# Eight graphs in a loop of pairs, or written out from the first to the last

## The chip, the cores and the metric

The kernel runs on one core of a Trainium2 chip. TensorE (PE) multiplies, VectorE (DVE) and ScalarE (ACT) do elementwise work, GpSimd (POOL) takes reciprocal square roots and adds a bias, and SyncE (SP) issues the DMAs. Each engine works through its own list of instructions in order and waits on semaphores for the others. The metric is the device time of one execution in microseconds (us); the times before are 3911.29, 3911.43 and 3912.75 us, with the median 3911.43.

## The reference

Eight independent graphs of 1024 nodes with 256 features and a 0/1 adjacency matrix each go through six attention passes; three of them are followed by a feed-forward layer. Cut to what matters:

```python
# one attention pass: scores from two vectors, masked softmax, weighted sum
e = leaky_relu(s_i[:, :, None] + s_j[:, None, :], 0.2)
att = softmax(where(adj, e, -big))               # passes 0 to 4 over columns, pass 5 over rows
h = att @ features
# the chain for each of the 8 graphs
x = layernorm(x + elu(attention_0(x)))           # features = x @ W0
for l in range(3):                               # 256 -> 1024 -> 256
    h = layernorm(y + attention(y)) * g1 + beta1
    y = layernorm(h + gelu(h @ W1[l] + b1[l]) @ W2[l] + b2[l]) * g2 + beta2
x = layernorm(x + y)
x = layernorm(x + elu(attention_4(x)))
x = layernorm(x + leaky_relu(attention_5(x)))    # features = x @ W3
```

## The kernel before

**Tiles and slots.** A pass over a graph is 16 tiles: eight blocks of 128 nodes times two halves of 512. For an attention tile PE puts mask and row term into a PSUM bank of `vu` (L1014, L1019), DVE makes the score `xt` (L1465), ACT makes the exponential `p32` (L1181, L1185 in pass 5), and PE contracts it with the features into `acc` in eight matmuls with eight weight loads (L1040; L1063 in pass 5). For a feed-forward tile PE makes the hidden values (L1077) from `W1` in two fp16 parts, `w1h` and `w1l`, ACT does the gelu, PE contracts with `w2` (L1090). `vu` has two banks and `p32` four buffers, and PE issues a tile's first products one to three tiles ahead of the contraction.

Two graphs, 0 and 1 of a pair, alternate. `SLOTS` has twelve slots a pair: 0 and 1 hold attention 0 of graph 0 and of graph 1, slots 2 to 7 an attention pass and a feed-forward pass each (layers 0, 1, 2), 8 and 9 attention 4, 10 and 11 attention 5. Slot 0, 1 and 8 to 11 have 16 tiles, the others 32.

**Written order.** All that is not a tile is a step with a place in `PLAN`: `"D12 A10"` puts the DVE part after tile 12 of the slot and the ACT part after tile 10. `foreground(k)` are the steps of the graph whose tiles run, `background(k)` those of the other graph, which is finished and made ready meanwhile: "mask" (DVE turns a block of adjacency, loaded by SP into one of two buffers of `adj_sb`, into a byte mask, L1240), "maskT" (transposed on PE and copied by ACT), "tr" and "proj" (transpose and projection), "split", "rows", "t", "s8", "max", "row_term", "rr" and "mean" (the softmax bound), "take" (DVE empties `acc`; the next pass's first contraction waits for it by `chunk_free`), "stats" and "norm". "l3", "l3_sum" and the last "stats" and "norm" finish a graph: ACT copies `acc` (L1170), DVE does L1448, L1452, L1338, L1354, and SP stores.

**Two programs.** `emit(False, 0, 0)` is run once after the setup. It loads graph 0, makes its masks and all that its first pass needs, and in between takes `W1` of the three layers apart: SP loads a layer's 1 MB into `x_cur`, ACT writes the high half (L1129), DVE the low half (L1413), SP stores both in DRAM (`w_split`, L857). The adjacency is loaded in pairs of blocks between these transfers. Then `nc.Fori` runs `emit(True, ...)` four times, a pair of graphs each. Its slot 0 carries the whole preparation of graph 1, masks at D0 to D7; SP issues x of graph 1 and then its adjacency at the start of the body. Slot 7 makes the masks of the next pair's graph 0 at D24 to D31, and slot 11 makes the rest of its preparation; in the last iteration both are done for graph 0 of the first pair, and not used. After slot 11 comes the "tail": the finish of graph 1, its store, a barrier, the clearing of the semaphores, the branch. At each layer SP reloads `w1h`, `w1l` and `w2` (L873, L874) once the graphs' last feed-forward pass has been contracted.

## Time and profile before

| | us |
|---|---|
| median of three runs | 3911.43 |
| profiled execution, device time | 3912.43 |
| its span in the trace | 3910.8 |

```profile
span 3910.8 us, 47827 instructions
PE 3422.5 (88%) x16332; PEld 2461.9 (63%) x16520; DVE 2714.3 (69%) x8324; ACT 1368.2 (35%) x2385; POOL 291.2 (7%) x214
...
PE   2789999998689999998867999999876899999986
...
DVE  2587676786567767778648767678765877667865
...
PEclk9899999999899999999989999999998999999998
```

The first two lines are the span with the number of instructions, and for each engine (PEld is the weight load of PE) the time busy, its share of the span and the instructions. The lines of digits cut the span into 40 equal slices, each digit the busy share in tenths; in the last of them it is the granted clock of TensorE. The span is 1.6 us shorter than the device time of the same execution.

### The profile page before, as it was taken

The page shows a single profiled execution, that of the slowest core. Times are in us where ns is not written, and L with a number is a line of the kernel's source. Part 1 is how long each engine was busy: PE and PEld are TensorE (multiplying, and loading weights), DVE is VectorE, ACT ScalarE, POOL GpSimd, SP SyncE. Part 2 cuts the span into 40 slices and gives each one's busy share as a digit, 9 for nine tenths or more (in the row PEclk, how much of TensorE's full clock was granted, in tenths as well). Part 3 has the DMA queues.
Part 4 walks back from the last instruction along what each step waited for, and adds up shares of the span by engine and source line. Part 5 has one row for each costly group of instructions (what it writes and reads, how often), then busy time and mean ns, then how long its engine had stood idle before and what let it go on. Part 6 is the DMA issues. An engine that isn't in the chain of part 4 may idle for free. (4 is left out here: it accounts for less than half of the span.)

```text
span 3910.8 us, 47827 instructions
## 1 busy us (share of the span) xinstructions
PE 3422.5 (88%) x16332; PEld 2461.9 (63%) x16520; DVE 2714.3 (69%) x8324; ACT 1368.2 (35%) x2385; POOL 291.2 (7%) x214
## 2 busy tenths in 40 slices
PE   2789999998689999998867999999876899999986
PEld 1466766666466777666645677666654667766665
DVE  2587676786567767778648767678765877667865
ACT  2333333334343333333433333333443333333344
POOL 0001100100000101010000001011000001101000
PEclk9899999999899999999989999999998999999998
DMA  4200000010110000010020000001002000000101
GB/s 158 76 1 1 22 1 33 1 33 9 51 50 1 1 22 14 20 33 1 22 87 1 1 22 1 33 1 33 1 22 87 1 1 22 1 33 1 33 1 33
DMA packets 52866, 94.14 MB, mean 24 GB/s; under 512 B 5984, under 2 KB 38144, under 8 KB 52608
## 3 DMA queue, kind: packets, MB, share of 16 engines
q1 hardware_dynamic: 52608, 90.89, 7.0%
q8 instruction: 139, 2.28, 0.2%
q14 instruction: 119, 0.97, 0.1%
HBM read 79.35 MB, written 11.53 MB: 23 GB/s over the span
## 5 line engine op out<-in xcount | busy, mean ns | idle before, releaser
L1040 PE MATMUL acc<-feat,p 128*128 128x258 f32 x4096 | 1017.6, 395 | 36.8 <-DVE e L1386 20.3
L1040 PEld LDWEIGHTS acc<-feat,p 128*128 128x128 f32 x4096 | 804.5, 198 | 204.8 <-issue 51.7
L1465 DVE SCALAR_TENSOR_TENSOR xt<-s_row,n8t,vu 128x512 f32<-128x512 f32 x768 | 561.3, 746 | 456.1 <-PE vu L1019 227.5
L1181 ACT ACTIVATE p<-xt,st 128x512 f32<-128x512 f32 x640 | 454.2, 723 | 1136.3 <-DVE xt L1465 1126.9
L1090 PE MATMUL acc<-w,p 128*128 128x256 f32 x3072 | 726.6, 379 | 6.8 <-DVE x_cur L1382 5.3
L1090 PEld LDWEIGHTS acc<-w,p 128*128 128x128 f32 x3072 | 582.6, 190 | 117.1 <-issue 9.0
L1293 DVE CUSTOM_DVE_ANT_0 junk<-t_row,mask 128x512 bf16<-128x512 f32 x656 | 412.6, 688 | 184.5 <-ACT t_row L1148 184.0
L1014 PE MATMUL vu<-maskT,ident_big 128*128 128x512 fp8e4 x768 | 301.7, 393 | 185.4 <-DVE xt L1465 108.5
L1202 POOL TENSOR_TENSOR rstd<-vare,neg_half 128x4 f32<-128x4 f32 x160 | 178.5, 1116 | 3504.7 <-DVE vare L1344 3504.7
L1190 ACT ACTIVATE p<-vu,b1c 128x512 f32<-128x512 f32 x384 | 262.6, 684 | 305.7 <-PE vu L1077 304.0
L1063 PE MATMUL acc<-feat,p 128*128 128x256 f32 x1024 | 260.7, 401 | 48.5 <-DVE feat L1404 38.8
L1077 PE MATMUL vu<-yTh,w1h 128*128 128x512 f16 x768 | 292.3, 381 | 7.0 <-issue 7.0
L1077 PE MATMUL vu<-yTh,w1l 128*128 128x512 f16 x768 | 291.0, 379 | 0.0
L1077 PE MATMUL vu<-yTl,w1h 128*128 128x512 f16 x768 | 291.0, 379 | 0.0
L1063 PEld LDWEIGHTS acc<-feat,p 128*128 128x128 f32 x1024 | 202.5, 201 | 99.5 <-DVE feat L1404 47.8
L1040 PE MATMUL acc<-x_in,p 128*128 128x258 f32 x1024 | 243.6, 382 | 7.4 <-DVE x_cur L1382 4.5
L1014 PEld LDWEIGHTS vu<-maskT,ident_big 128*128 128x128 bf16 x768 | 75.5, 98 | 261.0 <-DVE xt L1465 143.4
L1019 PE MATMUL vu<-rowr,pick_r 128*128 128x512 bf16 x580 | 229.4, 395 | 0.0
L1040 PEld LDWEIGHTS acc<-x_in,p 128*128 128x128 f32 x1024 | 192.6, 190 | 43.5 <-issue 11.9
L1185 ACT ACTIVATE p<-xt,cbias,keep 128x512 f32<-128x512 f32 x128 | 104.3, 815 | 163.3 <-DVE xt L1465 163.3
L927 PE MATMUL misc<-wg,yT 128*128 128x258 f32 x544 | 134.0, 388 | 17.3 <-ACT maskT L1121 12.9
L1359 DVE SCALAR_TENSOR_TENSOR x_cur<-x_cur,mv,ln_const 128x256 f32<-128x256 f32 x192 | 130.0, 738 | 26.9 <-POOL rstd L1202 26.9
(147 smaller groups left out, 3634.5 us busy)
## 6 DMA issues: line engine op xcount, KB each, us to landing
adj_sb<-in_adj_dram SPq DMA_DIRECT2D x72, 512.0 KB, 4.3
w<-in_L_gnn_W_dram SPq DMA_DIRECT2D x12, 1024.0 KB, 8.2
x_in<-in_x_dram SPq DMA_DIRECT2D x9, 1024.0 KB, 6.0
out_dram<-x_cur SPq DMA_DIRECT2D x16, 512.0 KB, 2.9
w1h<-w_split SPq DMA_DIRECT2D x12, 512.0 KB, 3.3
w1l<-w_split SPq DMA_DIRECT2D x12, 512.0 KB, 4.3
x_cur<-in_L_gnn_W_dram SPq DMA_DIRECT2D x3, 1024.0 KB, 10.2
w_split<-yTh SPq DMA_DIRECT2D x2, 512.0 KB, 2.6
```

Source lines behind the costliest of these rows:

```text
L927: last = pe.matmul(misc[:, c % 2, 0:R], yT[:, fc, c * P:(c + 1) * P], wg[:, w, fc, :], start=(fc == 0), stop=(fc == DC - 1))
L1014: pe.matmul(vu[:, T % 2, :], ident_big[:, :], maskT[g][:, j * N + half * HALF:j * N + (half + 1) * HALF], start=True, stop=False)
L1019: pe.matmul(vu[:, T % 2, :], pick_r[:, :], rowr[g][:, half * HALF:(half + 1) * HALF], start=False, stop=True).then_inc(v_ps, 1)
L1040: last = pe.matmul(acc[:, c, 0:R], p32[:, s, c * P:(c + 1) * P], moving(g, a)[:, j, :], start=(j == 0), stop=(j == NC - 1 and a not in (0, ...
L1063: last = pe.matmul(dst, p32[:, s, c * P:(c + 1) * P], feat[g][:, j, 0:D], start=(j == 0 and ic % 2 == 0), stop=(j == NC - 1), skip_group_c ...
L1077: last = pe.matmul(vu[:, T % 2, :], wt[:, fc, k * P:(k + 1) * P], y[:, fc, half * HALF:(half + 1) * HALF], start=(fc == 0 and i == 0), sto ...
L1090: last = pe.matmul(acc[:, c, 0:D], p32[:, s, c * P:(c + 1) * P], w2[:, k, :], start=(k == 0), stop=(k == KC - 1))
L1181: act.activation(p32[:, s, :], xt[:, A % RING, :], ACT.Exp, bias=t_j).then_inc(p_made, 1)
L1190: act.activation(p32[:, s, :], vu[:, T % 2, :], ACT.Gelu, bias=bias, scale=1.0 / WSCALE).then_inc(p_made, 1)
L1202: pool.tensor_tensor(rstd[:, cs], vare[:, cs], neg_half[:, cs], ALU.pow).then_inc(rstd_made, 1)
L1293: lag(dve.tensor_tensor_reduce(junk[:, c % 2, :], t_row[:, half * HALF:(half + 1) * HALF], m[:, col:col + HALF], 1.0, -3e38, ALU.subtract, ...
L1465: dve.scalar_tensor_tensor(out=xt[:, A % RING, :], in0=s8_row[g][:, half * HALF:(half + 1) * HALF], scalar=n8t[g][:, j:j + 1], in1=vu[:, T ...
```

## The change

`GRAPHS = 8`, and `SLOTS` runs over four pairs, 48 slots in all; there is one `emit()`, without `nc.Fori`, the barrier behind each pair and the clearing of semaphores. Graph numbers run to 7, buffers and semaphores are used again by parity, and the waits have constants. The cut diff:

```diff
+GRAPHS = 8
-SLOTS = [(g, passes) for passes in ROUNDS for g in range(2)]
+PAIR = [(g, passes) for passes in ROUNDS for g in range(2)]
+SLOTS = [(b + g, passes) for b in range(0, GRAPHS, 2) for g, passes in PAIR]
...
     "slot_10": [
...
         ("rr", (5,), "A15 P13"),
+        ("mask>", (0,), "D7.5"),
+        ("mask>", (1,), "D8"),
+        ("mask>", (2,), "D8.5"),
+        ("mask>", (3,), "D9"),
+        ("mask>", (4,), "D9.5"),
+        ("mask>", (5,), "D10"),
+        ("mask>", (6,), "D10.5"),
+        ("mask>", (7,), "D12"),
...
+    "weights_first": [
+        ("weight", (0, 1), "D4 A4"),
+    ],
+
+    "weights_next": [
+        ("weight", ("{l}", 1), "D1 A1"),
+    ],
...
-        steps.append(((step.rstrip(">"), NEXT if ahead else g, *(fill(x) for x in rest)),
-                      {p[0]: float(p[1:]) for p in places.split()}))
+        graph = g + 2 if step.endswith(">") else g
+        if graph < GRAPHS:
+            steps.append(((step.rstrip(">"), graph, *(fill(x) for x in rest)), {p[0]: float(p[1:]) for p in places.split()}))
...
 def background(k):
-    g = 1 - SLOTS[k][0]
+    pair, k = divmod(k, len(PAIR))
+    g = 2 * pair + 1 - PAIR[k][0]
     if 3 <= k <= 6:
-        return planned("slots_3_to_6", g, a=(k - 1) // 2 + 1, l=(k - 3) // 2)
-    if k == len(SLOTS) - 1:
-        return [((s[0], NEXT if s[0] in AHEAD else g, *s[2:]), at_) for s, at_ in planned("slot_11", g)]
-    return planned(f"slot_{k}", g)
+        weights = planned("weights_next", g, l=k // 2 - 1) if pair == 0 and k in (4, 6) else []
+        return weights + planned("slots_3_to_6", g, a=(k - 1) // 2 + 1, l=(k - 3) // 2)
+    if k == 0 and pair == 0:
+        return planned("slot_0", g)
+    if k in (0, len(PAIR) - 1):
+        g = g if k else g - 2
+        ahead = [((s[0], g + 2, *s[2:]) if s[0] in AHEAD else s, at_) for s, at_ in planned("slot_11", g)]
+        return [(s, at_) for s, at_ in ahead if s[1] < GRAPHS]
+    steps = planned(f"slot_{k}", g)
+    if pair == 0 and k == 1:
+        steps += planned("weights_first", g)
+    return steps
...
+                    def load_x(g):
+                        if g >= 2:
+                            sp_.wait_ge(r3_made, at(r3_made, "scale", g - 2, NC - 1))
+                            sp_.wait_ge(x_loaded[g % 2], 16 * (g // 2))
...
+                    def split_weights(l):
+                        if l == 0:
+                            sp_.wait_ge(mask_made, at(mask_made, "mask", 1, NC - 1))
+                        else:
+                            sp_.wait_ge(w_lo, l)
+                            store_halves(l - 1)
+                        sp_.dma_start(stage_w.rearrange("p (c d) -> p c d", c=DC),
+                                      W1[l].rearrange("(c p) d -> p c d", p=P)).then_inc(w_in, 16)
+                        if l >= 1:
+                            sp_.wait_ge(tile_done, TILES * (pass_index(1, "ffn", l - 1) + 1))
+                        load_second(l)
+                        if l == LAYERS - 1:
+                            sp_.wait_ge(w_lo, LAYERS)
+                            store_halves(l)
...
+                    load_x(0)
+                    load_adj(0)
+                    load_x(1)
+                    load_adj(1)
+                    split_weights(0)
+                    for g in range(0, GRAPHS, 2):
+                        for l in range(1, LAYERS):
+                            split_weights(l) if g == 0 else load_weights(g, l)
+                        if g + 2 < GRAPHS:
+                            load_adj(g + 2)
+                            load_weights(g + 2, 0)
+                            load_adj(g + 3)
+                            load_x(g + 2)
+                        store_graph(g)
+                        if g + 2 < GRAPHS:
+                            load_x(g + 3)
+                        store_graph(g + 1)
...
                         if name == "weight":
...
+                            l, k = rest
+                            act.wait_ge(w_in, 16 * at(w_hi, "weight", g, l, k))
+                            if l >= 1:
+                                act.wait_ge(tile_done, TILES * (pass_index(1, "ffn", l - 1) + 1))
+                                act.wait_ge(w_out, 32 * l)
+                            act.activation(halves_of(k)[0], stage_w, ACT.Copy, scale=WSCALE).then_inc(w_hi, 1)
```

So `W1` is loaded into `adj_sb` and split straight into `w1h` and `w1l`, in slots 1, 4 and 6 of the first pair, and the halves are stored for the later pairs; the preparation of graph 0 ahead of the first tile stays. In slot 0 of pairs 1 to 3 the background is the list "slot_11": the finish of the previous pair's odd graph (at D3 to D7), and the preparation of this pair's odd graph, whose masks were made in slot 10 of the previous pair. In the last pair no step is done for a graph after the eighth. `yTh` and `yTl` become views of `yT`. The feed-forward product itself is the same in both kernels: three fp16 matmuls, L1077.

## Rows read from the trace of the kernel before

**Rows 1.** Windows by stage: stretch, length, busy time of the engines, PE clock.

```profile
core 0: us, PE busy (x) PEld busy (x) DVE busy (x) ACT busy (x) POOL busy (x), PEclk, DMA share, GB/s
29.60:116.50 86.90, 29.70 (x148) 18.43 (x148) 26.51 (x69) 25.77 (x49) 0.00 (x0) 0.92 0.36 133
116.50:126.17 9.67, 1.98 (x7) 0.57 (x9) 2.56 (x4) 1.15 (x2) 0.00 (x0) 0.81 0.66 218
...
920.74:979.03 58.29, 48.35 (x223) 36.48 (x226) 36.70 (x118) 24.91 (x63) 1.01 (x1) 0.97 0.06 19
979.03:1046.93 67.90, 57.15 (x296) 42.05 (x300) 38.29 (x122) 32.03 (x74) 2.02 (x2) 0.92 0.05 16
1046.93:1073.86 26.93, 3.10 (x7) 0.70 (x9) 13.47 (x33) 3.22 (x6) 3.15 (x2) 0.58 0.36 120
1073.86:1147.84 73.98, 60.99 (x321) 44.77 (x324) 43.40 (x124) 31.64 (x64) 1.38 (x1) 0.95 0.22 72
1290.83:1380.55 89.72, 88.53 (x424) 63.69 (x428) 63.44 (x199) 30.78 (x46) 9.08 (x6) 1.00 0.00 1
3552.07:3655.92 103.85, 95.64 (x436) 66.66 (x440) 80.60 (x256) 30.82 (x47) 11.46 (x8) 0.97 0.10 31
3825.74:3893.60 67.86, 57.12 (x296) 42.04 (x300) 38.27 (x122) 32.04 (x74) 2.01 (x2) 0.92 0.05 16
3893.60:3910.80 17.20, 0.04 (x1) 0.00 (x0) 11.38 (x30) 2.07 (x4) 3.16 (x2) 0.62 0.18 61
```

**Rows 2.** Timeline of the preparation: start, duration, engine, line; idle time in brackets.

```profile
37.57 0.69 DVE L1240 TENSOR_SCALAR mask<-adj_sb 128x1024 uint8<-128x1024 int32 x1 [8.14 <-DMA adj_sb<-in_adj_dram]
...
50.91 2.29 DVE L1413 SCALAR_TENSOR_TENSOR yTl<-x_cur,yTh 128x2048 f16<-128x2048 f32 x1 [3.72 <-ACT yTh L1129]
...
79.28 0.69 DVE L1240 TENSOR_SCALAR mask<-adj_sb 128x1024 uint8<-128x1024 int32 x1 [0.54 <-DMA adj_sb<-in_adj_dram]
...
81.78 1.91 ACT L1129 ACTIVATE yTh<-x_cur 128x2048 f16<-128x2048 f32 x1
```

**Rows 3.** Timeline of the first slot's start.

```profile
116.75 0.81 PE L1014 MATMUL vu<-maskT,ident_big 128*128 128x512 fp8e4 x2 [1.70 <-PEq L770]
...
124.36 0.69 DVE L1240 TENSOR_SCALAR mask<-adj_sb 128x1024 uint8<-128x1024 int32 x1 [6.23 <-DMA adj_sb<-in_adj_dram]
```

**Rows 4.** Timeline of the seam between the first and the second pair.

```profile
1064.43 0.40 SPq L842 DMA_DIRECT2D x_in<-in_x_dram  x1
...
1067.77 0.61 PE L1014 MATMUL vu<-maskT,ident_big 128*128 128x512 fp8e4 x1 [20.84 <-issue]
```

**Rows 5.** Timeline, DVE, from slot 3 into slot 4 of the first pair.

```profile
427.91 0.75 DVE L1465 SCALAR_TENSOR_TENSOR xt<-s_row,n8t,vu 128x512 f32<-128x512 f32 x1 [1.41 <-PE vu L1019]
430.12 0.75 DVE L1465 SCALAR_TENSOR_TENSOR xt<-s_row,n8t,vu 128x512 f32<-128x512 f32 x1 [1.47 <-PE vu L1019]
431.85 0.76 DVE L1380 TENSOR_TENSOR feat<-acc,x_cur 128x256 f32<-128x256 f32 x2 [0.98 <-PE acc L1090]
```

**Rows 6.** Timeline, PE, slot 11 of the first pair.

```profile
1033.34 3.78 PE L1063 MATMUL acc<-feat,p 128*128 128x256 f32 x8 [5.16 <-DVE feat L1404]
```

**Rows 7.** Timeline, DVE, in slot 10 of the second pair.

```profile
1891.00 0.75 DVE L1465 SCALAR_TENSOR_TENSOR xt<-s_row,n8t,vu 128x512 f32<-128x512 f32 x1 [2.74 <-PE vu L1019]
...
1896.89 0.75 DVE L1465 SCALAR_TENSOR_TENSOR xt<-s_row,n8t,vu 128x512 f32<-128x512 f32 x1 [4.49 <-remote]
1901.60 0.69 DVE L1293 CUSTOM_DVE_ANT_0 junk<-t_row,maskT 128x512 bf16<-128x512 f32 x1 [3.97 <-ACT s_row L1155]
```

**Rows 8.** DMA issues (count, KB each, us to landing) and instruction queue of the page.

```profile
q8 instruction: 139, 2.28, 0.2%
...
adj_sb<-in_adj_dram SPq DMA_DIRECT2D x72, 512.0 KB, 4.3
```

**Rows 9.** Timeline, PE, in slot 10 of the second pair.

```profile
1871.76 1.89 PE L1063 MATMUL acc<-feat,p 128*128 128x256 f32 x8
...
1873.92 1.89 PE L1063 MATMUL acc<-feat,p 128*128 128x256 f32 x8
```

More of the change, by code:

```diff
@@ new lines, in background, with timetable @@
+    if pair == 0 and k == 1:
+        steps += planned("weights_first", g)
+    return steps
+AHEAD = ("maskT", "tr", "proj", "split", "rows", "t", "s8", "max", "row_term", "mean", "rr")
+def timetable(engine):
+    first = [x for c in range(8) for x in (("mask", 0, c), ("maskT", 0, c))]
+    for half in range(2):
+        first += [("tr", 0, 0, half)] + [("proj", 0, 0, c) for c in range(4 * half, 4 * half + 4)]
+    first += [x for half in range(2) for x in (("split", 0, 0, half), ("rows", 0, 0, half), ("t", 0, 0, half),
+                                               ("s8", 0, 0, half), ("max", 0, 0, half, tuple(range(8))))]
+    first += [("row_term", 0, 0), ("mean", 0, 0), ("rr", 0, 0)]
+    parts = {"mask": "D", "maskT": "PA", "tr": "PA", "proj": "PA", "split": "D", "rows": "PA",
+             "t": "PA", "s8": "PA", "max": "D", "row_term": "D", "mean": "PAD", "rr": "PA"}
+    table, start = [(-1.0, s) for s in first if engine in parts[s[0]]], 0
@@ L517, in timetable @@
         start += TILES * len(passes)
-    table += [(start + at_[engine], s) for s, at_ in planned("tail", 1) if engine in at_]
+    table += [(start + at_[engine], s) for s, at_ in planned("tail", GRAPHS - 1) if engine in at_]
     return sorted(table, key=lambda entry: entry[0])
@@ L613, in build @@
         yT = sb("yT", [P, DC, N], F32)
-        yTh, yTl = sb("yTh", [P, DC, N], F16), sb("yTl", [P, DC, N], F16)
+        yTh, yTl = (yT[:, k, :].bitcast(F16).rearrange("p (c n) -> p c n", c=DC) for k in range(2))
         adj_sb = sb("adj_sb", [P, 2, N], I32)
@@ L799, in run, with halves_of @@
             def run(engine, tile, step):
[L801 to L806 removed]
                 for place, s in tables[engine]:
[L808 removed]
+                    if place < 0:
                         step(*s)
[L811 to L820 removed]
+                for T in range(ALL_TILES):
+                    tile(T, *PASSES[T // TILES], T % TILES)
+                    for place, s in tables[engine]:
+                        if T - 1 < place <= T:
+                            step(*s)
+                for place, s in tables[engine]:
+                    if place > ALL_TILES - 1:
+                        step(*s)
+            stage_w = adj_sb[:, :, :].rearrange("p k n -> p (k n)").bitcast(F32)
+            def halves_of(k):
+                return [m[:, :, :].rearrange("p c n -> p (c n)") for m in (w1h, w1l)]
             def where(a, n):
                 return (n // 2, n % 2) if a == 5 else (n % NC, n // NC)
[L826 to L828 removed]
             with nc.Block() as block:
@@ L884, in _ @@
+                    for k in range(2):
+                        sp_.wait_ge(stored[k], 16 * GRAPHS)
                 @block.tensor
@@ L1033, in aggregate @@
                         s = T % RING
-                        if n == 0 and not prepared(g, a):
+                        if n == 0:
                             wait_features(g, a)
@@ L1042, in aggregate @@
                         if j == NC - 1 and a in (0, 4):
-                            if half == 0 and not prepared(g, a):
+                            if half == 0:
                                 pe.wait_ge(mean_lo, at(mean_lo, "mean", g, a))
```

188 lines of the change are left out of this document (65 added, 123 removed).

## Prediction

> **What bounds the kernel now.** I read the page's digits first, then windows by stage, then the timeline where a stage begins. The stages are found by counting the contractions, eight weight loads to a tile: the first pair lasts 947.7 us, from its first contraction at 126.17 to the next pair's at 1073.86 [rows 1]. In the middle slots PE is the bound: slot 3 takes 89.72 us for 32 tiles with PE busy 88.53, the clock at 1.00 and DVE busy 63.44 [rows 1]. No transfer and no other engine counts there, and the change leaves slots 2 to 9 of pairs 1 to 3 as they are, but for slot 7 of the last pair. The time that can move lies at the ends. The preparation ahead of the loop takes 86.90 us with PE busy 29.70; the way to the first contraction 9.67 more; and the seam between two pairs 26.93 us with PE busy 3.10, after a slot 11 of 67.90 and ahead of a slot 0 of 73.98 [rows 1]. The seam comes three times, and slot 11 of the last pair (67.86) carries as much PE work as the others, 57.12, though nobody uses what it prepares.
>
> All terms are made against the profiled execution: 3912.4 us, which is a span of 3910.8 and 1.6 around it, and 1.0 above the median of 3911.4.
>
> **Term 1, the start.** Gone from it are three loads of W1, the two halves of each and their stores. In the trace the first mask is at 37.57 and the eighth at 79.28 [rows 2], since SP puts each further pair of adjacency blocks behind a weight load. After the change blocks 2 to 7 wait for nothing but their two buffers. A pair then costs a mask of 0.69 and a landing of 4.3 [rows 2, 8], 5.0 us, and three pairs behind the first put mask 6 at 52.6 and mask 7, 1.3 later, at 53.9: 25.4 us earlier. What follows the eighth mask is the same chain. ACT's 1.91 us for the third weight stood in it at 81.78 [rows 2]; I take 1.1 of it. The barrier before the loop, of whose 1.70 us idle [rows 3] I take 1.2, is gone. At the start of slot 0 DVE waited 6.23 us for the first block of graph 1 [rows 3], issued behind that graph's x at the top of the body. SP now has both behind graph 0's masks, so the first two blocks are there: 6.2 us. Together -33.9. Bounds: -21 if the chain of blocks gains only half of that, -37 if a block lands in 3.3 us instead of 4.3.
>
> **Term 2, the weights in slots 1, 4 and 6 of the first pair.** In slot 1 both halves are made at place 4, W1 having been asked for since slot 0's last mask. ACT has room; DVE's 2.29 us [rows 2] I count in full with 0.2 for its wait: +2.5. In slots 4 and 6 it is not so. `w1h` may be overwritten only when slot 3 (5) is contracted, and ACT's step, at place 1, waits for that. Behind it on DVE stand the third score of the new slot and then the take, for which PE's first contraction waits. Today the scores of tiles 1 and 2 are at 427.91 and 430.12, and the take follows the last contraction at 431.85 [rows 5]. After the change the take comes behind ACT's 1.91, DVE's 2.29 and a score of 0.75 [rows 2, 5]: 4.95 us with PE idle. After a similar idle stretch of 5.16 us the trace has eight matmuls at 3.78 us [rows 6] where eight take 1.89 [rows 9], half the clock, 1.2 GHz instead of 2.4. I add 1.7 for that. Twice 6.6 and 2.5 give +15.7. Lower bound 0, if all were hidden; upper +24, with both halves, the clock and a wait for the load. SP issues more here, two stores and a load a layer, but nobody waits behind them: the load of w2 waits for the same contraction as before, and the next adjacency is due only in slot 7.
>
> **Term 3, the three seams.** Slot 11, seam and slot 0 are 67.9 + 26.9 + 74.0 = 168.8 today [rows 1]. Written out, slot 11 runs into slot 12. Its last contraction comes behind the first three products of the next slot, one of which waits for a score, and the next one behind ACT's copies of `acc`: 2.8 us more, 70.7. Slot 12 is slot 0 with other company. Its eight masks (8 x 0.69 = 5.5 us of DVE [rows 2]) have gone to slot 10, the finish of the odd graph has come, 11.38 us of DVE [rows 1]. DVE goes from 43.4 to 49.3 us in a slot of 74, and has its idle time in the first half, where the finish stands. The cold start of PE's clock at the seam (0.58 [rows 1]) goes too. I let gain and load cancel and keep 74.0. That gives 144.7, -24.1 a seam, -72.3 in all. Bounds a seam: -12.7 if the whole finish comes on top (85.4), and -33 if slot 12 takes what slot 11 takes (67.9) and nothing is lost between them; times three, -38 and -99. What is late next in the seam is then the copy of `acc`, as it is today between slots 10 and 11.
>
> **Term 4, the masks in slot 10, three times.** DVE is in order there and PE waits for its scaled features. The idle stretches that could take them are 2.74, 4.49 and 3.97 us [rows 7], more than 5.5. But a block can be issued only when the mask two before it is made, and lands 4.3 us later [rows 8], while the places 8, 9, 10 are one tile apart. So masks 2 and 4 wait for their blocks, mask 4 holds up the scaling of column 4 by about 1.5 us, mask 0 another by 0.6, and mask 7 falls where DVE has no gap. +3 a pair, +9; bounds 0 and +8 a pair (four full landings less the idle stretches).
>
> **Term 5, what the last pair leaves out.** Slot 7 loses eight masks of 0.69; DVE is busy 80.60 of 103.85 us there [rows 1], and at its end PE waits for it: -3.5, between -5.5 and 0. Slot 11 loses the whole preparation. What is left are 16 tiles, which follow each other at 2.16 us where nothing is between them (1871.76 to 1873.92 [rows 9]), 34.6 us, and the finish of the even graph on DVE beside them, of which I let 4.8 show: 39.4 for 67.9, -28.5. Bounds: -33.3 if nothing shows, -20 if the chain of scores and scaling sets the pace at 3 us a tile. The end after it, 17.20 us [rows 1], stays.
>
> **The sum.** -33.9 + 15.7 - 72.3 + 9.0 - 3.5 - 28.5 = -113.5. 3912.4 - 113.5 = 3798.9 against the profiled execution, 3798 as a median. The feed-forward products in fp16 parts are in both kernels and give nothing. `yTh` and `yTl` inside `yT` cost nothing: the projections and the feed-forward passes that use them are slots apart. Nor does SP's new order: x of an even graph is asked for behind the adjacency of the odd one, whose last block is free before the eighth scaling for which x waits anyway.
>
> **Rivals.**
>
> *A, the seams give half.* The finish of the odd graph, the take of attention 0 and the maxima meet on DVE, slot 12 becomes 85 us (-12.7 a seam, +34), and slot 10's blocks wait in full (+5 a pair, +15): 3847. For it: DVE is in order, and slot 11, with the same background list, has tiles where PE waited 5.16 us for it [rows 6]. Against it: DVE is busy 38.29 of 67.90 us in that slot with an even graph's finish in it [rows 1].
>
> *B, all gives more.* Slot 12 is as short as slot 11 (-6 a seam, -18), the masks are free (-9), half of the weight stall is hidden (-6): 3765. For it: the idle stretches [rows 7]. Against it: attention 0's own steps are longer on DVE than pass 5's scaling.
>
> *C, the longer program is fetched too late.* The loop's body stands once in memory, the written-out one four times. At the way back to slot 0, 3.3 us pass from SP's first issue (1064.43) to PE's first product (1067.77), with 20.84 us of idle put down to issue [rows 4]; this is PE restarting. If straight code cost as much at each of PE's 139 instruction packets [rows 8], it would lose 459 us: 4257. It beats the gain from 35 packets on. Against it: the packets carry 2.28 MB, 69 bytes for each of the page's 32,852 instructions of PE and PEld, so in every iteration the body is fetched anew already, and slot 3 runs at 88.53 of 89.72 beside that [rows 1]. The Trainium skill ("Runtime: NRT & Kernel Launch", Instruction fetch mechanics) says that fetching runs ahead in sequence and is hidden, and that a taken branch breaks it. By that rule C costs 0 and the 3.3 us at each way back go, as term 3 has it; the trace agrees for the body.
>
> *D, the removed time was no time.* The start and the seams wait for something else that stays (a DMA, a chain of small steps) and the sum of the added waits eats what is left: about 3911. The timeline names what DVE and PE waited for at both places, so this is improbable.
>
> **How the numbers follow.** The forecast has 0.63, A 0.15, B 0.16, C 0.04, D 0.02. A measurement of this kernel can tell about 0.2% (8 us) from no change. Faster: 0.63 + 0.15 + 0.16 = 0.94; within: D, 0.02; slower: C, 0.04. For the range, the bounds of term 3 (+34, -27) and of the terms 1 and 4 (+13, +15 upwards, -3 and -9 downwards) don't all come together; I take 3762, just below B, to 3838, which leaves the worst half of A, C and D out.
>
> **What would show it.** The first contraction of slot 0 near 92 instead of 126.17, and the eighth mask near 54. In slots 4 and 6 of the first pair a wait of PE's first contraction of about 5 us that the other pairs have not; these slots 96 us long. From the first contraction of slot 11 to that of slot 13, 145 us instead of 169, with no stretch over 5 us in which PE does nothing. Slot 10 of the first three pairs 61 us, of the last 58.3. The last slot 11 under 42. Slots 3 and 5 unchanged at 89.7; if these grew, C would be at work. Wrong would be the forecast with a slot 12 over 80, or with weight slots that are as long as before.

## The result, and the profile after

The changed kernel takes 3791.55 us (median of 4 runs, 3785.9 to 3793.88) where the kernel before takes 3911.36 (4 runs, 3908.04 to 3912.75): a ratio of 0.9693 with the 95% interval [0.9676, 0.971]. Forecast were 3798 us with the range 3762 to 3838. The profiled execution took 3792.48 us, its span is 3790.7.

The page of the changed kernel: span, busy time by engine, and the digits of the granted clock in 40 slices.

```profile
span 3790.7 us, 47281 instructions
PE 3417.6 (90%) x16372; PEld 2449.4 (65%) x16372; DVE 2693.8 (71%) x8258; ACT 1348.4 (36%) x2340; POOL 287.0 (8%) x214
...
PEclk9999999999999999999999999999999999999998
```

PE is busy for 3417.6 us, as before within 5 (3422.5). The clock's row has no 8 left but the last. What went is time in which PE stood still. The windows of the changed kernel by stage (columns as in [rows 1]) show where:

```profile
core 0: us, PE busy (x) PEld busy (x) DVE busy (x) ACT busy (x) POOL busy (x), PEclk, DMA share, GB/s
29.50:93.01 63.51, 32.30 (x155) 19.60 (x156) 21.97 (x70) 21.54 (x48) 0.00 (x0) 0.89 0.35 116
309.90:404.60 94.70, 88.73 (x428) 63.67 (x429) 65.51 (x200) 32.30 (x47) 9.07 (x6) 1.00 0.04 13
404.60:496.10 91.50, 90.40 (x428) 64.81 (x428) 63.49 (x199) 31.15 (x47) 9.07 (x6) 0.98 0.06 23
1827.20:1889.20 62.00, 50.33 (x226) 37.15 (x226) 41.81 (x126) 24.73 (x63) 1.01 (x1) 0.94 0.21 68
964.90:1034.10 69.20, 58.02 (x308) 41.55 (x308) 40.57 (x126) 34.60 (x79) 2.01 (x2) 0.95 0.10 31
1034.10:1104.70 70.60, 59.16 (x324) 42.76 (x324) 49.03 (x146) 32.44 (x65) 3.39 (x3) 0.97 0.05 16
3735.40:3790.70 55.30, 35.07 (x152) 27.30 (x152) 36.02 (x94) 15.10 (x33) 5.17 (x4) 0.84 0.12 39
```

In this order: preparation to the first contraction, slots 3 and 4 of the first pair, slot 10 of the second pair, slot 11 and slot 12 around the first seam, last slot 11 with the tail. Laid beside the same stretches of before [rows 1], slot by slot from first contraction to first contraction:

| part | forecast, us | measured, us |
|---|---|---|
| start of the first contraction, 126.17 to 93.01 | -33.9 | -33.2 |
| W1 splits in the first pair: slots 1, 3, 4, 5, 6 | +15.7 | +1.8 +5.0 +1.8 +4.9 +4.0 = +17.4 |
| three seams, slot 11 to the end of slot 12 | -72.3 | -28.9 -28.1 -29.2 = -86.2 |
| masks in slot 10, three pairs | +9 | +4.2 +3.7 +4.5 = +12.4 |
| last slot 7 | -3.5 | -0.7 |
| last slot 11 and tail | -28.5 | -29.8 |
| sum | -113.5 | -120.1 |

The spans differ by 120.1; small shifts elsewhere (slot 0 of the first pair -1.4, slots 1 of the later pairs +3.5, smaller ones the other way) cancel. Of the +4.0 of slot 6, about 1.6 are not the split's: before the change this slot took 92.4 us in the first pair and 94.0 in the others.

The first and the last mask of the preparation, DVE, in the timeline of the changed kernel (start, duration, engine, line, operation, idle time in brackets):

```profile
36.58 0.69 DVE L1268 TENSOR_SCALAR mask<-adj_sb 128x1024 uint8<-128x1024 int32 x1 [7.30 <-DMA adj_sb<-in_adj_dram]
...
53.87 0.69 DVE L1268 TENSOR_SCALAR mask<-adj_sb 128x1024 uint8<-128x1024 int32 x1 [2.52 <-DMA adj_sb<-in_adj_dram]
```

The eighth mask stood at 79.28 us [rows 2] and stands at 53.87, 2.47 us behind the one before it on average. The first seam in the timeline of the changed kernel:

```profile
1033.43 2.06 ACT L1198 ACTIVATE e<-acc 128x512 f32<-128x512 f32 x4 [0.16 <-PE acc L1086]
...
1034.17 2.08 PE L1063 MATMUL acc<-feat,p 128*128 128x258 f32 x8 [0.35 <-ACT e L1198]
1034.54 2.48 DVE L1476 SCALAR_TENSOR_TENSOR e<-e 128x1024 f32<-128x1024 f32 x2
```

Where PE's first product of a pair had 20.84 us of idle time before it [rows 4], no such pause is left: the next pair's first contraction waits 0.35 us for ScalarE's copy of `acc`, and VectorE begins the finish while PE works.

### The profile page after: what moved, and what is told of

Its sections match the earlier page's. It is cut to its first block and busy times, and to the rows that moved or that the text cites. A ratio compares the mean times of both kernels' runs of the same rounds, so it can differ in the third digit from the quotient of the medians.

```text
span 3790.7 us, 47281 instructions
## 1 busy us (share of the span) xinstructions
PE 3417.6 (90%) x16372; PEld 2449.4 (65%) x16372; DVE 2693.8 (71%) x8258; ACT 1348.4 (36%) x2340; POOL 287.0 (8%) x214
## 5 line engine op out<-in xcount | busy, mean ns | idle before, releaser
L1320 DVE CUSTOM_DVE_ANT_0 junk<-t_row,mask 128x512 bf16<-128x512 f32 x640 | 402.2, 686 | 189.8 <-ACT t_row L1176 189.4
L1104 PE MATMUL vu<-yT,w1h 128*128 128x512 f16 x1536 | 458.1, 380 | 7.0 <-issue 4.8
L1042 PE MATMUL vu<-rowr,pick_r 128*128 128x512 bf16 x768 | 300.1, 391 | 0.0
L1104 PE MATMUL vu<-yT,w1l 128*128 128x512 f16 x768 | 291.0, 379 | 0.0
L1104 PEld LDWEIGHTS vu<-yT,w1h 128*128 128x128 f16 x1536 | 139.0, 98 | 169.9 <-issue 35.4
L1289 DVE CUSTOM_DVE_ANT_0 junk<-feat,score_v 128x256 bf16<-128x256 f32 x384 | 140.2, 420 | 6.0
```

The lines of the kernel that those rows point to most:

```text
L1042: pe.matmul(vu[:, T % 2, :], pick_r[:, :], rowr[g][:, half * HALF:(half + 1) * HALF], start=False, stop=True).then_inc(v_ps, 1)
L1104: last = pe.matmul(vu[:, T % 2, :], wt[:, fc, k * P:(k + 1) * P], y[:, fc, half * HALF:(half + 1) * HALF], start=(fc == 0 and i == 0), sto ...
L1289: lag(dve.tensor_tensor_reduce(junk[:, k, 0:D], moving(g, a)[:, c, 0:D], score_v[:, a - 1, k, :], 1.0, 0.0, ALU.mult, ALU.add, st[g][:, k, ...
L1320: lag(dve.tensor_tensor_reduce(junk[:, c % 2, :], t_row[:, half * HALF:(half + 1) * HALF], m[:, col:col + HALF], 1.0, -3e38, ALU.subtract, ...
```

## Experiments on the seam

**The finish alone.** All of the odd graph's finish is done ahead of the next pair's tiles; the rest of the change stays.

```
         ahead = [((s[0], g + 2, *s[2:]) if s[0] in AHEAD else s, at_) for s, at_ in planned("slot_11", g)]
+        if k == 0:
+            ahead = [(s, at_ if s[0] in AHEAD else {e: -0.5 for e in at_}) for s, at_ in ahead]
```

> The changed kernel with one edit: the finish of the odd graph (copy of the last accumulators, leaky relu, sum, layer norm) is done ahead of the first tile of the next pair instead of between its tiles 2 and 7; no barrier, no loop, no new order of transfers. Each seam became 28.9 us shorter by the change. Theory O (overlap of the finish carries half or more of that): each of the three seams grows by 13 to 16 us, of which part is TensorE's weaker clock after the pause: 3791.6 + 40 to 48 = 3832 to 3840 us. Rival L (the gain was the loop's end: barrier, clearing of semaphores, the way back, x and adjacency asked for anew): a seam grows by less than 5 us, below 3807 us. Rival A (overlap is all of it): 28 us a seam, about 3878 us.

Measured: 3845.96 us (4 runs), ratio to before 0.983 [0.9814, 0.9846]. Slot 11 is 15.8, 14.6 and 15.8 us longer than in the changed kernel, slot 12 0.8 longer each time. PE in the timeline of this kernel at the first seam, where the last contraction began at 1033.69:

```profile
1051.70 0.61 PE L1039 MATMUL vu<-maskT,ident_big 128*128 128x512 fp8e4 x1 [16.12 <-DVE xt L1495]
```

A pause of 16.12 us for the finish. Theory O holds: 48.5 of the 86.2 us of the seams are the overlap of the finish. The time is 6 us above the range that O gave; the trace has 2.2 of it in the preparation and 2.5 in slots 1.

**The landing of the output.** One wait more than the kernel just shown.

```
                         dve.wait_ge(v_ps, T + 1)
+                        if a == 0 and n == 1 and g >= 2 and g % 2 == 0:
+                            dve.wait_ge(stored[1], 32 * (g // 2))
```

> The kernel with the finish of the odd graph alone at the seam (3846 us) and one wait more: at each of the three seams VectorE's second score of the new pair waits until the output of the odd graph has landed in memory, as the program before did at the end of each pair. Theory T (the 28.9 us of a seam are the finish, 16.2 as measured, then the landing of the stores, then the way back of the loop, 2 to 4, and the wait for adjacency): the landing costs 4 to 6 us a seam, 3858 to 3864 us. Rival U (the landing lies beside something that takes as long anyway): under 1 us a seam, 3846 to 3849 us.

Measured: 3853.24 us (4 runs), ratio to before 0.9852 [0.9837, 0.9867], 7.3 above the kernel with the finish alone by the medians. VectorE and SP at the first seam:

```profile
1048.86 0.37 SPq L886 DMA_DIRECT2D out_dram<-x_cur  x1
1051.97 1.41 DVE L1497 SCALAR_TENSOR_TENSOR xt<-s_row,n8t,vu 128x512 f32<-128x512 f32 x2 [3.14 <-DMA out_dram<-x_cur]
```

VectorE waits 3.14 us. Slots 11 and 12 together grow by 6.2, 6.3 and 5.1 us, and slot 1 behind them is 2.0 shorter each time, so a seam costs 3.2 to 4.4 us net. The landing counts, at and below the lower edge of theory T, and the total is 5 us below its range; U (under 1 us a seam) is out. The medians differ by less than the seams do (7.3 for 11.7 us): in this profile the first contraction comes 2.1 us earlier and the slots 10 are together 2.8 us shorter, which the edit does not explain.

**The loop alone, taken from the kernel before.**

```
-        with nc.Fori(0, B // 2) as pair_no:
-            emit(True, pair_no, (pair_no + 1) % (B // 2) if B > 2 else 0)
+        for pair_no in range(B // 2):
+            emit(True, pair_no, (pair_no + 1) % (B // 2))
```

> The kernel before with one edit: the hardware loop over the pairs is written out four times; barriers, clearing of semaphores, order and places of all steps stay. Theory L: the way back of the loop costs each engine some 3.3 us at a seam, where nothing runs beside it: 3 x 3.3 = about 10 us less, 3901 us. Rival N: the way back is hidden behind the wait for x and the first adjacency block, and nothing changes: 3911 us within 3. Rival C: a program four times as long has its instructions fetched late, and every pair after the first is longer by some us or more: above 3915 us. [...]

Measured: 3905.82 us (10 runs, 3901.16 to 3908.03), ratio 0.9985 [0.9975, 0.9995]. That is 5.2 us less by the medians, half of the forecast and between the ranges of L and N. The first mask behind the first seam, in the kernel before:

```profile
1072.05 0.69 DVE L1240 TENSOR_SCALAR mask<-adj_sb 128x1024 uint8<-128x1024 int32 x1 [2.46 <-DMA adj_sb<-in_adj_dram]
```

And the same seam of this kernel:

```profile
1062.53 0.38 SPq L842 DMA_DIRECT2D x_in<-in_x_dram  x1
1062.58 0.58 PE L1014 MATMUL vu<-maskT,ident_big 128*128 128x512 fp8e4 x1 [16.74 <-PEq L770]
...
1069.71 0.69 DVE L1240 TENSOR_SCALAR mask<-adj_sb 128x1024 uint8<-128x1024 int32 x1 [5.33 <-DMA adj_sb<-in_adj_dram]
```

PE starts 0.05 us behind SP's issue of x instead of 3.34 [rows 4]: the way back costs what theory L said. But the first mask stands 7.2 us behind that issue and 7.6 with the loop, and the tile behind it waits for it. VectorE's wait for the first adjacency block grows from 2.46 to 5.33 us, so most of the 3.3 us is replaced by that wait, as rival N has it: counted from the start of slot 11, PE's first product comes 4.2 us earlier and the first contraction 1.3. Slots 11 and 12 together are 2.4, 4.4 and 3.9 us shorter in this profile; it is the fastest of the ten executions, so these 10.7 us are more than the usual one has. Rival C is refuted: the program four times as long is not slower, and its instruction packets are 133, against 139 [rows 8]. The Trainium skill ("Runtime: NRT & Kernel Launch", Instruction fetch mechanics) says that fetching ahead in sequence is mostly hidden, and that a taken branch to a place outside the fetched window waits for its fetch. This trace agrees in kind with both; that the 3.3 us are such a fetch, and not the rest of the way back, no run shows.

**The masks put back behind the seam.** Slot 12 gets the steps of slot 0, masks included, beside the finish; slot 10 loses its masks. SP asks for two adjacency blocks early and for the others behind x.

> The changed kernel with the masks of the odd graph put back from slot 10 of the pair before (VectorE, places 7.5 to 12) to slot 0 of its own pair (places 0 to 7), with the transposes, projections and row maxima at the places that slot had before; everything else of the seam (finish beside the tiles, no barrier, x and the first two adjacency blocks asked for early) stays. In the changed kernel slot 10 is 4.1 us longer than before in each of three pairs, and the slot behind the seam takes 70.6 us. Theory M (moving the masks paid): slot 10 wins back 4.1 us, and the slot behind the seam, which then has masks of 0.7 us beside the finish on VectorE, grows by 6 to 9 us: 2 to 5 us a seam worse, 3798 to 3807 us. Rival Z (the move was not needed): the seam grows by no more than slot 10 wins: 3785 to 3793 us. Rival H (the masks are late, since each block of adjacency waits for the mask two before it): 10 us a seam or more, above 3820 us.

Measured: 3793.5 us (4 runs, 3791.57 to 3805.53), ratio 0.9708 [0.9689, 0.9727], the same as the changed kernel within the intervals. Slot 10 wins 3.3, 3.7 and 4.5 us; slot 11 is 2.0, 0.8 and 2.1 longer, slot 12 2.6 each time, and slots 1 are 1.4 shorter in two pairs. This is nearest to rival Z: the masks cost about the same in either place. Z's bound is missed by little, the seams grow by 12.7 us where slot 10 wins 11.5, and the time is 0.5 us above its range. It also says where part of the forecast's error lies: slot 12 without masks is 2.6 us shorter than with them.

With these the 86.2 us of the seams come apart: 48.5 overlap of the finish, 17.7 in slots 11 and 12 for the landing of the output (of which 6.0 come back in slot 1), 10.7 the loop by its fastest profile, and 9.3 left. The parts come from different kernels, and that they add up is assumed; with the loop's 5.2 us by the medians about 15 would be left. The left part is about the 2.46 us that VectorE waits there for the first adjacency block before the change, and the start of an empty pipeline; it was not tried by itself.

## Experiments on the preparation

**The split left out of the kernel before.** The preparation only loads adjacency and x, with no W1, no split and no store; the feed-forward passes read a piece of the adjacency of the same size where the halves of W1 were, so this kernel computes something else. Its slots behind the preparation take what they took (slots 3 and 4 of the first pair 89.72 and 89.73 us).

> The kernel before without the splitting of W1 in its preparation: the adjacency blocks of graph 0 follow each other, no 1 MB load, no ScalarE and VectorE split, no store of the parts. What is left out is computed nowhere, and the feed-forward passes read as w1h and w1l a piece of the adjacency of the same size. Two programs, loop, barriers and seams stay. Term 1 of the prediction (33.9 us, measured 33.2) holds two things: the split's share of the preparation, and the border between the two programs. Theory P (the split is most of it): 26 to 28 us less, 3883 to 3885 us, and the first contraction near 99. Rival Q (the border is most of it: barrier, clearing, x and adjacency of graph 1 asked for anew, a pipeline that starts empty): under 15 us less, above 3896 us.

Measured: 3887.17 us (4 runs), ratio 0.9937 [0.9922, 0.9953]. The first contraction starts at 100.58, 25.6 us earlier than before. The time is 24.3 us less, 2 us short of the range of theory P and far from rival Q. So of the 33.2 us at the start, 25.6 are the split in the preparation; the other 7.6 are put down to the border between two programs, which the change removes too, by subtraction only, and the start of the changed kernel differs by 3 us between executions.

**x of graph 0 later.**

```
-                    load_x(0)
-                    load_adj(0)
+                    load_adj(0, range(4))
+                    load_x(0)
+                    load_adj(0, range(4, NC))
```

> The changed kernel with one edit: x of graph 0 (1 MB) is asked for behind the first four adjacency blocks of graph 0 instead of ahead of them. The first mask stands at 36.58 us, 7 us after the setup, and the eight masks follow every 2.45 us. Theory B (two buffers: a block's landing of 4.3 us and its mask of 0.7 set the 2.45 us, and the DMA engines, busy 0.75 of this stretch, have room): x rides along, all masks are 2 to 4 us earlier, and so is the first contraction, 3788 to 3790 us. Rival G (bandwidth sets the 2.45 us): the masks behind block 4 lose what the first win, and nothing changes, 3791 to 3793 us. Rival X (x is late for its transposes at 56 us): slower by 1 to 5 us.

Measured: 3792.01 us (4 runs), ratio 0.9695 [0.968, 0.971]: no change. The fifth and the last mask of this kernel, DVE:

```profile
45.93 0.69 DVE L1269 TENSOR_SCALAR mask<-adj_sb 128x1024 uint8<-128x1024 int32 x1 [4.30 <-DMA adj_sb<-in_adj_dram]
...
52.18 0.69 DVE L1269 TENSOR_SCALAR mask<-adj_sb 128x1024 uint8<-128x1024 int32 x1 [1.43 <-DMA adj_sb<-in_adj_dram]
```

The first mask comes 2.2 us earlier, the fifth waits 4.30 us while x goes over, and the last is 1.7 us earlier; the first contraction is too (91.33), which is within what executions differ by. Rival G comes closest: the time is in its range. Up to 54 us the transfers move 245 GB/s in the changed kernel and 254 here; that this rate sets the pace was not tried by itself.

## Experiment on the weights

First the place in question in the changed kernel, all engines, start of slot 4 of the first pair:

```profile
399.25 1.91 ACT L1157 ACTIVATE w1h<-adj_sb 128x2048 f16<-128x2048 f32 x1 [2.42 <-PE acc L1117]
...
401.19 2.29 DVE L1441 SCALAR_TENSOR_TENSOR w1l<-adj_sb,w1h 128x2048 f16<-128x2048 f32 x1 [5.18 <-ACT w1h L1157]
...
404.06 1.41 DVE L1409 TENSOR_TENSOR feat<-acc,x_cur 128x256 f32<-128x256 f32 x4
...
404.62 3.63 PE L1063 MATMUL acc<-feat,p 128*128 128x258 f32 x8 [4.97 <-DVE feat L1409]
```

VectorE stands 5.18 us for `w1h`, then splits for 2.29, and only then takes the feed-forward result out of `acc`, for which PE has waited 4.97 us; the contraction that follows takes 3.63 us, where the same eight matmuls take 1.89 at the full clock [rows 9]. Since slots are cut at the first contraction, the wait shows as the length of slot 3 (and 5).

```
-        ("weight", ("{l}", 1), "D1 A1"),
+        ("weight", ("{l}", 1), "D8 A8"),
```

> The changed kernel with one edit: the splits of layers 1 and 2 (ScalarE makes w1h, VectorE w1l) stand after tile 8 of slots 4 and 6 instead of after tile 1. In the changed kernel slots 3, 4, 5 and 6 of the first pair are 5.0, 1.8, 4.9 and about 2.6 us longer than before. Theory S (the stall): w1h is made where the transfer of W1 has just landed and the feed-forward pass has just ended, and the tiles behind it find TensorE idle for 4.97 us; with seven tiles in between, the split falls beside running tiles, of whose slack it takes no more than before; both waits of some 5 us go, and with them the part of slots 4 and 6: 3791.6 - 2 x 5 - about 3.5 = 3778 us, slots 3 and 5 of the first pair back at 89.7 to 90. Rival W (the work): 1.91 us of ScalarE and 2.29 of VectorE cost what they are long wherever they stand, since VectorE sets the pace of short tiles: at most 3 us gained, 3789 to 3793 us. Rival D: the later split is late for the first feed-forward tile or for the transfers behind it, and slots 4 and 6 grow by more than slots 3 and 5 lose: slower than 3792 us.

Measured: 3785.12 us (4 runs, 3783.59 to 3785.61), ratio to before 0.9675 [0.9659, 0.9691]. Slots 3 and 5 lose 4.84 us each (89.88), slot 4 0.8, slot 6 nothing. The first contraction of slot 4 and the split in the timeline of this kernel:

```profile
402.60 1.98 PE L1063 MATMUL acc<-feat,p 128*128 128x258 f32 x8
...
415.20 1.89 ACT L1157 ACTIVATE w1h<-adj_sb 128x2048 f16<-128x2048 f32 x1
...
417.13 2.29 DVE L1441 SCALAR_TENSOR_TENSOR w1l<-adj_sb,w1h 128x2048 f16<-128x2048 f32 x1 [2.65 <-ACT w1h L1157]
```

Theory S holds for the stall and for the clock behind it: the wait is gone, and the first contraction of slot 4 takes 1.98 us instead of 3.63. It does not hold for all of the 3.5 us it counted on in slots 4 and 6, since the split has a price in its new place: the tile behind it comes 0.8 us later in slot 4 and 2.1 in slot 6 than it does without a split. That part is what rival W says. Slot 4 keeps 1.0 us over its 89.7 and slot 6 about 2.6 over the 94.1 of the next pair, so the time lies between the ranges of both. The medians differ by 6.4 us, the slots named by 10.5; this profile's preparation is 2.65 us longer, for no reason that the edit gives.

## Experiments on the masks in slot 10

One mask of slot 10 of the third pair in the changed kernel, DVE:

```profile
2773.60 0.69 DVE L1268 TENSOR_SCALAR mask<-adj_sb 128x1024 uint8<-128x1024 int32 x1 [1.62 <-DMA adj_sb<-in_adj_dram]
```

Waits like these, 7.7 us in the first pair's slot 10, were my first suspect. The kernel with three edits has the splits late, x later, the split of layer 0 after tile 9 of slot 1, and the masks apart:

```
-        ("mask>", (0,), "D7.5"),
-        ("mask>", (1,), "D8"),
...
+        ("mask>", (0,), "D1"),
+        ("mask>", (1,), "D3"),
...
```

> The changed kernel with the splits of layers 1 and 2 after tile 8 of slots 4 and 6 (measured alone: 3785.1), the split of layer 0 after tile 9 of slot 1 instead of after tile 4, x of graph 0 behind four adjacency blocks, and the masks of slot 10 at places 1, 3, 5, 6.5, 8, 9.5, 11 and 12.5 instead of 7.5 to 12 in steps of half a tile. Theory V (a mask in slot 10 costs VectorE its wait for an adjacency block, 1.0 to 2.9 us each, more than its own 0.69 us; with 1.5 tiles from mask to mask the block has landed): slot 10 returns from 62.5 to 59 or 60 us in three pairs, 6 to 10 us in all, slot 1 of the first pair gives back 1 us and x 2 to 3: 3785 - 6 to 14 = 3771 to 3779 us. Rival R (the masks' own 5.5 us of VectorE are the price, and the waits are slack): slot 10 stays at 61.5 to 63, 3781 to 3785 us.

Measured: 3778.32 us (5 runs, 3775.74 to 3782.13), ratio 0.9661 [0.9648, 0.9674]. In the first pair's slot 10 no wait of a mask is left, and in the third pair's neither, for instance

```profile
2774.59 0.69 DVE L1269 TENSOR_SCALAR mask<-adj_sb 128x1024 uint8<-128x1024 int32 x1
```

and slot 10 takes 62.6, 62.2 and 62.1 us, as with them. Theory V falls, though the time lies in its range: slots 3 to 5 of the first pair give 10.5 us against the changed kernel and the start 2.5, slot 1 of the first pair nothing (54.2 us). Next, one mask a tile at places 2 to 9, in the changed kernel alone and in the one with three edits:

> The changed kernel with one edit: the eight masks of slot 10 stand at places 2, 3, 4, 5, 6, 7, 8 and 9, one tile apart. With them at 7.5 to 12 slot 10 takes 62.0 to 62.8 us in three pairs, without them 58.3; with 1 to 12.5 the waits for adjacency were gone and it took 62.0 to 62.6 all the same. The windows show why: up to place 11 the slot runs like the one without masks, and the masks at 11 and 12.5 fall where VectorE is busy without a gap (3.8 of 4 us) and where TensorE, once it has waited, goes on at a granted clock of 0.78. Theory K (a mask costs only where it meets that stretch, and most of its price is the clock): slot 10 is back at 58.3 to 59.2, 3 to 4 us a pair, about 10 in all: 3780 to 3783 us. Rival W (VectorE's 5.5 us cost what they cost wherever they are, since its chain of maxima is late by them): slot 10 stays above 61 us, 3788 to 3793 us.

> The kernel with three edits (3778.3 us: splits of W1 later, x of graph 0 behind four blocks, masks of slot 10 at 1 to 12.5) with the masks at places 2 to 9 instead. Theory K: about 10 us less, 3766 to 3770 us. Rival W: 3776 to 3780 us.

Measured: 3796.05 us (5 runs), ratio 0.9704 [0.9691, 0.9718], and 3783.84 us (5 runs), ratio 0.9675 [0.9661, 0.9688]. Slot 10 takes 62.6 to 62.8. Both are 3 to 4 us above even what rival W allowed, and the first contraction of the first of them comes at 96.1. Theory K falls as it was put: keeping the masks out of the late stretch doesn't help. Neither placing is better than the one it replaced. The starts of the contractions within slot 10 of the second pair, in us from the slot's first, tell more:

| tile | masks in slot 12 | places 1 to 12.5 | places 2 to 9 |
|---|---|---|---|
| 4 | 11.20 | 11.20 | 11.80 |
| 6 | 18.16 | 18.16 | 19.35 |
| 10 | 37.07 | 37.67 | 38.27 |
| 11 | 39.54 | 41.79 | 42.33 |
| 14 | 53.30 | 55.86 | 56.63 |
| 16 (slot's end) | 58.31 | 62.19 | 62.61 |

In these placings masks move a tile by 0.6 us at a time or not at all. Most of the loss arises from tile 10 on, much the same for both. So the last placing has the masks where they had moved nothing:

```
-        ("mask>", (3,), "D6.5"),
...
-        ("mask>", (5,), "D9.5"),
-        ("mask>", (6,), "D11"),
-        ("mask>", (7,), "D12.5"),
...
+        ("mask>", (3,), "D7"),
...
+        ("mask>", (5,), "D9"),
+        ("mask>", (6,), "D9"),
+        ("mask>", (7,), "D10"),
```

> The kernel with three edits (3778.3 us) with the masks of slot 10 at places 1, 3, 5, 7, 8, 9, 9 and 10. The starts of the contractions tile by tile say which masks moved a tile: those at 1, 3, 5, 6.5 and 8 none, two at 9 and one at 10 none in one of the pairs, one of those at 4 and one of those at 6 0.6 us each, the one at 11 0.6 us. In each placing so far the contraction of tile 10, 2.00 us in the kernel with no masks here, took 3.2 to 3.7 after tile 10 had come 0.6 to 1.2 us late, and what hangs on it kept 2 us more. Theory K2 (the price is a tip of the clock, set off by any mask that makes a tile late): with all eight at places where they moved nothing, tile 10 starts 37.1 us into the slot, its contraction takes 2.0 us and the slot 58.3 to 59.2: 9 to 11 us less in all, 3767 to 3770 us. Rival W2 (a slot with eight masks in it tips there in any case, by VectorE's or the DMA's share): tile 11 starts at 41.7 or later and the slot stays at 62 to 63, 3776 to 3782 us.

> The kernel with three edits once more, on the same chip as the one with the free places, since the start of the first contraction differed between executions by up to 5.6 us (90.5 to 96.1) that no edit explains: 3774 to 3784 us. Both theories on the masks expect slot 10 at 62.0 to 62.7 here, as before.

Measured on one chip: 3775.75 us (5 runs, 3771.84 to 3777.81), ratio 0.9657 [0.9643, 0.967], and 3780.2 us (5 runs, 3779.62 to 3782.93), ratio 0.9671 [0.9658, 0.9684]. Tile 6 came 0.6 us late after all, tile 10 at 37.66 in every pair; so the premise of K2 was not met. But the three pairs part there: slot 10 takes 58.88 us in the first pair and 62.17 and 62.00 in the others. PE of the last kernel at tile 10, in the first and in the second pair:

```profile
927.75 1.99 PE L1087 MATMUL acc<-feat,p 128*128 128x256 f32 x8 [0.37 <-DVE feat L1434]
```

```profile
1849.92 3.42 PE L1087 MATMUL acc<-feat,p 128*128 128x256 f32 x8 [0.38 <-DVE feat L1434]
1853.27 0.60 PE L987 MATMUL misc<-rows,pick_s 6*128 6x512 bf16 x1
```

The contractions of tiles 12 and 13 in the first and in the second pair, and that of tile 14 in the second:

```profile
935.13 5.41 PE L1087 MATMUL acc<-feat,p 128*128 128x256 f32 x16 [2.37 <-DVE feat L1434]
```

```profile
1858.93 3.72 PE L1087 MATMUL acc<-feat,p 128*128 128x256 f32 x16 [2.36 <-DVE feat L1434]
...
1868.45 3.06 PE L1087 MATMUL acc<-feat,p 128*128 128x256 f32 x8
```

And windows of the same kernel (columns as above): the contraction of tile 10 in the one pair and in the other, tiles 12 and 13 in the first pair, then the two whole slots:

```profile
927.70:930.20 2.50, 2.45 (x10) 1.63 (x11) 1.88 (x5) 0.66 (x3) 0.00 (x0) 1.00 0.00 0
1849.90:1854.00 4.10, 4.08 (x10) 2.44 (x11) 1.84 (x5) 0.62 (x3) 0.00 (x0) 0.58 0.00 0
935.10:940.50 5.40, 5.37 (x17) 4.17 (x18) 5.12 (x23) 0.32 (x2) 0.00 (x0) 0.68 0.00 0
890.10:949.00 58.90, 48.67 (x226) 36.50 (x227) 41.07 (x125) 24.84 (x63) 1.38 (x1) 0.97 0.20 63
1812.20:1874.40 62.20, 50.34 (x226) 37.22 (x226) 41.19 (x125) 24.93 (x63) 1.38 (x1) 0.95 0.18 60
```

Same instructions, same start in the slot, same wait ahead of it: in one pair the clock is granted at 1.00 and eight matmuls take 1.99 us, in the other it is at 0.58, most of the way down to the lower of its two levels (1.2 of 2.4 GHz), and they take 3.42. The clock falls in the first pair too, only later: the sixteen matmuls of tiles 12 and 13 take 5.41 us at 0.68 there and 3.72 in the other pair, and 5.41 in the kernel before as well, which has no masks in this slot. There it costs little: VectorE is busy with its maxima for 5.12 of these 5.40 us, and PE's next product follows without a wait, where in the other pair PE waits 0.88 us for VectorE. At tile 10 it costs more: the product behind the contraction, from which VectorE's next maxima are made, comes 1.4 us later, and VectorE waits 3.28 us for them instead of 1.64. At tile 14 the clock has fallen once more (3.06 us for eight), and 3.3 us are lost by the slot's end, with VectorE busy for 41.1 and 41.2 us in both. So VectorE's 5.5 us for eight masks are not the price. Over the ten profiles with masks in slot 10 (nine kernels, thirty such slots), it took 58.9 us in this one and 61.2 to 63.1 in the other 29; in the kernel with the masks behind the seam 59.2, 58.3 and 58.3. That the clock's fall is the loss at tile 10 is shown; what a mask has to do with where it falls is not. A mask is not needed for it: with the masks behind the seam, the contraction of tile 10 in the first pair takes 2.82 us at a clock of 0.72, and that is the slot of 59.2 us. In the kernel with three edits, in the 4 us before the fall, PE is busy 1.44 us at a granted clock of 1.00, and so it is in the one without masks there, where the clock stays for the next 4 us:

```profile
2771.00:2775.00 4.00, 1.44 (x10) 0.91 (x8) 3.78 (x16) 0.05 (x1) 0.00 (x0) 1.00 0.00 0
2775.00:2779.00 4.00, 3.02 (x12) 2.05 (x10) 3.93 (x11) 1.49 (x3) 0.00 (x0) 0.78 0.00 0
```

```profile
2784.60:2788.60 4.00, 1.44 (x10) 0.93 (x8) 3.76 (x16) 0.07 (x1) 0.00 (x0) 1.00 0.00 0
2788.60:2792.60 4.00, 3.63 (x18) 2.15 (x16) 2.83 (x9) 1.97 (x5) 0.00 (x0) 1.00 0.00 0
```

The kernel with the free places beats both kernels: 3775.75 us against 3791.55 and 3911.36, its interval [0.9643, 0.967] apart from the changed kernel's [0.9676, 0.971]. Against the changed kernel's profile, slots 3 to 5 of the first pair give 10.5 us of that and the start 1.1; its lead over the kernel with three edits, 4.5 us on one chip, is mainly the one slot 10 whose clock did not fall at tile 10 (3.2 us), and need not repeat.

## Why the prediction was right, by its steps

The total was missed by 6.6 us, which is less than the seams alone were missed by (13.9): the weights, the masks and slot 7 together came out 7.9 us dearer than forecast and hid half of it. So the sum is nearer than its terms, and that part is luck. The mechanism of the two large terms, start and seams, held.

**Term 1, start** (-33.9, measured -33.2): right, and for the reasons given. The eighth mask was forecast near 54 and is at 53.87; the first contraction near 92 and is at 93.01. The split was 25.6 of it (26.5 in the forecast), the rest, put down to the border, 7.6 (7.4).

**Term 2, weights** (+15.7, measured +17.4): the stall of 4.95 us at slots 4 and 6 is there (4.97), and undoing it gave 9.7 us back. The 1.7 us of clock laid to each stall are there too: the contraction behind it takes 3.63 us and, with the stall gone, 1.98. What the sum lacked is small: slot 6 costs 4.0 us, of which 1.6 are that the same slot before was shorter than in the other pairs; slot 1, where no stall is, cost 1.8 for 2.5.

**Term 3, seams** (-72.3, measured -86.2): the step that was off is "I let gain and load cancel and keep 74.0". Slot 12 takes 70.6, which is 10.2 of the 13.9 us. The masks that it has no more are worth 2.6 us, as the masks put back show, and the finish beside its tiles costs nothing visible. Slot 11 takes 69.3 to 70.5 for 70.7. Each seam lies inside the bounds given (-12.7 to -33); half of it or more is the finish.

**Term 4, masks in slot 10** (+9, measured +12.4): the size is near by luck, the ground was wrong. It was reasoned from VectorE's idle time and the waits for adjacency. The waits can all go with nothing gained; the loss begins with one contraction at a lower clock, and what hangs on it.

**Term 5, last pair** (-32.0, measured -30.4): slot 11 as forecast. In slot 7 the step took VectorE's 5.5 us of masks as partly on the path; they lie in the feed-forward half, at places 24 to 31, where VectorE has no score to make, and leaving them out gives 0.7 us.

**The signs.** The wait of 5 us is where it was foretold, but it ends slots 3 and 5, which grow to 94.7 us; the text had called that a sign of rival C. It is not: the later pairs keep 89.7, and moving the split took the growth away. Slot 4 takes 91.5 us and slot 6 96.4, for 96. From the first contraction of slot 11 to that of slot 13 pass 140 to 141 us for 145, and slot 10 takes 62.0 to 62.8 for 61. The one pause of PE over 5 us there, 5.15 in slot 11, is the one that stood there before [rows 6].

**The rivals.** A (seams give half, 3847) would have needed slot 12 at 85 us; it takes 70.6, though VectorE is busy for 49.03 us in it. B (3765) was nearly right in the seams (13.9 of its 18 us), wrong in free masks and a hidden stall; the better placing of the weights then gave a part of it. C (long program, 4257): slots 3 to 5 of the later pairs take 89.72 us as before, with 132 instruction packets, and the unrolled kernel before is not slower. D: the removed time did arrive.

## What to carry to other kernels

At a border between iterations, list what stands in a row there (finish, landing of the output, way back, first load) and price each: taking away one alone can bring half, since the next wait stands behind it, as the loop's 3.3 us did behind the first adjacency block. A step that waits for another engine and stands ahead of a tile's own work on an engine cost nearly its whole wait here (4.8 of 5.2 us) and the clock behind it; the same step seven tiles later cost 1.0 us in one slot and 2.6 in the other. And read a contraction's duration, not only the waits: a loss that stays when the waits of the added steps are gone can be the clock, and a fall of the clock costs by what waits for that contraction.

## What the runs showed of the hardware

The granted clock can part ways at the same instruction: at tile 10 of slot 10, with the same work and start, 1.00 in one pair and 0.58 in the next, and where it fell there, 1.4 us of one contraction became 3.3 us of the slot, with a second fall at tile 14. In the first pair it fell as well, at tiles 12 and 13 (5.41 us for sixteen matmuls instead of 3.72), and cost little. The start is not fixed: with the preparation of the changed kernel the first contraction came between 93.0 and 96.1 us in six executions, with the masks waiting for the adjacency's transfers, and the same kernel with three edits had it at 90.5 and at 92.3. So differences of under 3 us between medians were not read as effects.
